# Four self-attention stages rearranged: output one group later, no barrier behind the projections, rotation from PSUM, norms with tokens in partitions

## The edit

- Output: the output projection of group G-1 is issued behind the turns of group G, not before them. The turns of a group wait for the additions of two groups back. ScalarE takes the exponentials of the next group behind the copies of this group's turned probabilities, not before them.
- No barrier behind the projections: engines wait on semaphores for what they use (each weight, each block of queries). The masks of a block of queries follow that block; the bias matmuls of the first scores are issued before the wait for the masks.
- First exponentials: they stand behind the first pair of value copies, not all four.
- Layer 1: VectorE adds the bias and multiplies by cosine or sine in one instruction from PSUM, in blocks of 512 columns; GpSimd only adds the two parts. The scale of the queries goes into the mask.
- Layer 2: values are projected right behind the keys. Squares, on VectorE, are the stationary operand of matmuls against a 128x8 head mask, which leaves norms with tokens in partitions (128x256 in all). Root, sum and reciprocal act on that; the ratio is widened by two products and spread back by matmuls with the identity.
- Layer 3: the latent projections go first, the products of weights after them, and a barrier inside is replaced by waits.

```diff
@@ loop of self_attention, TensorE
-            if G and i < 2:
-                pe.wait_ge(*st.at('x_added', 2 * (G - 1) + i + 1))
+            if G == 0 and i < 2:
+                pe.wait_ge(*st.at('values', 2 * (i + 1)))
+            if G >= 2 and i < 2:
+                pe.wait_ge(*st.at('x_added', 2 * (G - 2) + i + 1))
...
         scores(0)
-        values()
+        if L != 2:
+            values()
         for G in range(GROUPS):
             if G + 1 < GROUPS:
                 scores(G + 1)
-            if G:
-                out(G - 1)
             for i in range(4):
                 turn(G, i)
                 if i:
                     weighted(G, i - 1)
             weighted(G, 3)
+            if G:
+                out(G - 1)
         out(GROUPS - 1)
@@ ScalarE
+        masks = cst['pairmask'] if q_scale == 1.0 else q_masks
+        for g in range(C):
+            for n in range(2):
+                a.wait_ge(*q_done(2 * g + n))
                 for h in range(2):
                     a.activation(qm[:, g, 8 * n:8 * n + 8, h, :], ...
-                                 ACT.Copy, scale=cst['pairmask'][:, h:h + 1]).then_inc(st['q_masked'], 1)
+                                 ACT.Copy, scale=masks[:, h:h + 1]).then_inc(st['q_masked'], 1)
+        if L == 0:
+            project_act(k, st, kt, (2, 3), 'k_mm', 'k_out')
...
+        if L != 2:
+            values_out(0)
         exponentials(0)
+        if L != 2:
+            for n in range(1, T // 2):
+                values_out(n)
         for G in range(GROUPS):
-            if G + 1 < GROUPS:
-                exponentials(G + 1)
             for i in range(4):
...
                 a.copy(pt[i % 2][:], ps[:, TURN + i % 2, :]).then_inc(st['pt'], 1)
+            if G + 1 < GROUPS:
+                exponentials(G + 1)
             a.wait_ge(*st.at('so_mm', 4 * (G + 1)))
@@ rotated (layer 1), VectorE and GpSimd
+        for i, (x, n, m, cols) in enumerate(blocks):
+            v.wait_ge(*st.at('rot_mm', i + 1))
...
+            for u, (o, col, by) in enumerate(((x[:, m, cols], 'b' + n, 'cosine'), (swapped[i % 4][:], 'b' + n + 's', 'sine'))):
+                v.scalar_tensor_tensor(by_batch(o), by_batch(ps[:, 2 * (i % 4) + u, :]), k.col(name + col)[:, m:m + 1],
+                                       cst[by][:].unsqueeze(1).broadcast_to([P, 8, S]), ALU.add, ALU.mult).then_inc(st['rot_parts'], 1)
...
+            p.wait_ge(*st.at('rot_parts', 2 * (i + 1)))
+            p.tensor_tensor(x[:, m, cols], x[:, m, cols], swapped[i % 4][:], ALU.add).then_inc(st['rot_sum'], 1)
@@ silu_normed (layer 2), TensorE then VectorE
+        for t in range(T):
+            pe.wait_ge(*st.at('silu', t // 2 + 1))
+            for c in range(C):
+                mm = pe.matmul(ps[:, t // 2, (t % 2) * D:(t % 2 + 1) * D], k.XNT[:, c, t * P:(t + 1) * P], w['Wv'][:, c, :],
...
+        for i in range(len(blocks)):
+            pe.wait_ge(*st.at('squares', i + 1))
+            for u in range(4):
+                t = 4 * (i % 2) + u
+                mm = pe.matmul(ps[:, NORMS, (4 * t + i // 2) * 8:(4 * t + i // 2 + 1) * 8], sq[:, i, u * P:(u + 1) * P], headsel[:],
...
+        for i in range(len(blocks)):
+            pe.wait_ge(*st.at('ratio', 3 + i // 4))
+            for u in range(4):
+                t = 4 * (i % 2) + u
+                mm = pe.matmul(ps[:, i, u * P:(u + 1) * P], wide[:, t, i // 2, :], k.cst['ident'][:], start=True, stop=True)
...
+        v.wait_ge(*st.at('norm', 1))
+        v.tensor_scalar(ratio[:], norm[:], 1e-6, None, ALU.add).then_inc(st['ratio'], 1)
...
+        v.reciprocal(ratio[:], ratio[:]).then_inc(st['ratio'], 1)
...
+            v.tensor_tensor(wide[:, :, 2 * i:2 * i + 2, :].rearrange("p t c (e d) -> p t (c e) d", d=HD), ratio_x, norm_x,
+                            ALU.mult).then_inc(st['ratio'], 1)
+        for i, (x, n, m, cols) in enumerate(blocks):
+            v.wait_ge(*st.at('spread', i + 1))
+            v.scalar_tensor_tensor(x[:, m, cols], ps[:, i, :], k.col(name + n)[:, m:m + 1], x[:, m, cols], ALU.mult,
+                                   ALU.mult).then_inc(st['by_norm'], 1)
```

More of the change, by code:

```diff
@@ L903, in self_attention @@
     row = name + 'bo' in BIAS_ROWS
-    headblk = st.tile("headblk", [P, P]) if L == 2 else None
-    n_loads = 1 + len(w) + (L == 2)
+    headsel = st.tile("headsel", [P, H // 2]) if L == 2 else None
     OUTS = 4 if L == 1 else 2
@@ L910, in begin_sp @@
         for n, tile in w.items():
-            sp.dma_start(tile[:], by_rows(dram[name + n])).then_inc(st['weights'], 16)
-        sp.dma_start(bias[:], dram[table]).then_inc(st['weights'], 16)
+            sp.dma_start(tile[:], by_rows(dram[name + n])).then_inc(st['in_' + n], 16)
         if L == 2:
-            sp.dma_start(headblk[:], dram['c_headblk']).then_inc(st['weights'], 16)
+            sp.dma_start(headsel[:], dram['c_headmask']).then_inc(st['in_headsel'], 16)
+        sp.dma_start(bias[:], dram[table]).then_inc(st['in_table'], 16)
         if row:
@@ L919, in begin_pe @@
         layernorm_pe(k, st, xn)
-        nc.tensor.wait_ge(*st.at('weights', 16 * n_loads))
         nc.tensor.wait_ge(*st.at('xnt', T // 2))
@@ L926, in begin_pool @@
         p.tensor_copy(ident_r[:], cst['ident'][:])
-        p.wait_ge(*st.at('weights', 16 * n_loads))
-        p.tensor_copy(bias_parts[0][:], bias[:]).then_inc(st['table_hi'], 1)
+        p.wait_ge(*st.at('in_table', 16))
+        p.tensor_copy(bias_parts[0][:], bias[:]).then_inc(st['table_parts'], 1)
         if L == 0:
-            p.wait_ge(*st.at('table_hi', 1))
-            p.tensor_tensor(bias_parts[1][:], bias[:], bias_parts[0][:].bitcast(F32), ALU.subtract)
+            p.wait_ge(*st.at('table_parts', 1))
+            p.tensor_tensor(bias_parts[1][:], bias[:], bias_parts[0][:].bitcast(F32), ALU.subtract).then_inc(st['table_parts'], 1)
     begin_sp()
@@ L937, in self_attention @@
     begin_pool()
-    st.made(zeroed=1, table_hi=1)
     if row:
@@ L941, in self_attention @@
         st.made(row=16)
-    st.made(weights=16 * n_loads)
+    st.made(zeroed=1, table_parts=len(bias_parts), in_table=16, **{'in_' + n: 16 for n in w})
+    if L == 2:
+        st.made(in_headsel=16)
     bv, src = None, XNT
     wv, wo = w.get('Wv'), w.get('Wo')
+    q_scale, own = 1.0, ()
     if L == 0:
+        nc.tensor.wait_ge(*st.at('in_Wq', 16))
         project_pe(k, st, w['Wq'], XNT, (0, 1), 'q_mm', 'q_out')
+        nc.tensor.wait_ge(*st.at('in_Wk', 16))
         project_pe(k, st, w['Wk'], XNT, (2, 3), 'k_mm', 'k_out')
         project_dve(k, st, qt, (0, 1), 'q_mm', 'q_out', scale)
-        project_act(k, st, kt, (2, 3), 'k_mm', 'k_out')
         st.made(q_mm=4, q_out=4, k_mm=4, k_out=4)
+        q_done, k_done, own = (lambda i: st.at('q_out', i + 1)), st.at('k_out', 4), ('q_mm', 'q_out', 'k_mm', 'k_out')
     elif L == 1:
-        rotated(k, st, name, w, qt, kt, scale)
-        bv = k.col(name + 'bv')
+        rotated(k, st, name, w, qt, kt)
+        bv, q_scale = k.col(name + 'bv'), scale
+        q_done, k_done, own = (lambda i: st.at('rot_sum', i + 1)), st.at('rot_sum', 8), ('rot_mm', 'rot_parts', 'rot_sum')
     elif L == 2:
-        silu_normed(k, st, name, w, qt, kt, headblk)
+        silu_normed(k, st, name, w, qt, kt, headsel, vals)
+        q_done, k_done = (lambda i: st.at('by_norm', i + 1)), st.at('by_norm', 8)
+        own = ('silu_mm', 'silu', 'squares', 'norm_mm', 'norm', 'ratio', 'spread', 'by_norm')
     else:
@@ L959, in self_attention @@
         wo = None
-    nc.all_engine_barrier()
+        q_done, k_done = (lambda i: st.at('q_out', i + 1)), st.at('k_out', 4)
+        own = ('uq_mm', 'uq_out', 'uv_mm', 'uv_out', 'uk_mm', 'uk_out', 'lat_mm', 'lat_out', 'ckv_mm', 'ckv_out', 'q_mm',
+               'q_out', 'k_mm', 'k_out')
     nsrc = wv.shape[1]
@@ L967, in self_attention @@
     smax = [st.tile(f"smax{u}", [P, ROWS, 2 * UNITS]) for u in range(2)]
+    q_masks = st.tile("q_masks", [P, 2])
     total = [st.tile(f"total{u}", [P, ROWS, 2 * UNITS]) for u in range(2)]
@@ L981, in scores @@
             else:
-                pe.wait_ge(*st.at('q_masked', 4 * C))
+                pe.wait_ge(*st.at('table_parts', len(bias_parts)))
+                pe.wait_ge(*q_done(3))
+                pe.wait_ge(*k_done)
             for r in range(ROWS):
@@ L986, in scores @@
                     pe.matmul(ps[:, r, :].rearrange("p (a n) -> p a n", a=2), ident_r[:], row, start=(i == 0), stop=False)
+            if G == 0:
+                pe.wait_ge(*st.at('q_masked', 4 * C))
             for a in range(2):
@@ L997, in values @@
         def values():
+            if L < 2:
+                pe.wait_ge(*st.at('in_Wv', 16))
             for t in range(T):
@@ L1021, in weighted @@
             if i == 0:
-                pe.wait_ge(*(st.at('ot', OUTS * G) if G else st.at('values', 2 * T // 2)))
+                pe.wait_ge(*(st.at('ot', OUTS * G) if G else st.at('values', T)))
             for h in range(2):
@@ L1034, in out @@
```

(154 more changed lines are left out.)

## The computation

```python
x = x + _L0_attn_ref(_layernorm(x), ...)   # likewise L1, L2, L3

# L0: no biases, ALiBi table (causal) on the scores
q, k, v = split(x @ w_in.T)
out = softmax(q @ k.T / sqrt(16) + alibi) @ v @ w_out.T

# L1: grouped keys and values, rotary positions, causal
q = rope(x @ Wq + bq); k = rope(repeat(x @ Wk + bk)); v = repeat(x @ Wv + bv)
out = softmax(causal(q @ k.T / sqrt(16))) @ v @ Wo + bo

# L2: silu, norms of every head taken out and put back, causal
q, k, v = silu(x @ Wq.T), silu(x @ Wk.T), silu(x @ Wv.T)
r_q, r_k = norm(q, axis=-1), norm(k, axis=-1)          # of each head
scores = (q / (r_q + 1e-6)) @ (k / (r_k + 1e-6)).T * (r_q * q_scale) * (r_k * k_scale).T
out = softmax(causal(scores)) @ v @ Wo.T

# L3: latent keys and values, causal
c_kv = x @ W_dkv.T
q = x @ W_dq.T @ W_uq.T
k_eff = W_dq.T @ W_uq.T @ W_uk; v_eff = W_uv.T @ W_o.T
out = softmax(causal(q_heads @ k_eff @ c_kv.T / sqrt(16))) @ c_kv @ v_eff
```

## The kernel as it stood

| | |
|---|---|
| median of 3 runs | 4396.65 us (4395.05 to 4397.58) |
| profiled execution | 4396.63 us, span 4395.3 us |
| mean granted clock of TensorE | 0.923 of full speed |
| PE busy | 3875.9 us (88%) |
| DVE busy | 2843.5 us (65%) |
| ACT busy | 2145.3 us (49%) |
| POOL busy | 1628.9 us (37%) |

### Its profile

How to read it: one execution, slowest core, us unless ns; L and a number is a source line. 1 busy time by engine, 2 the same in 40 slices (tenths; PEclk the granted TensorE clock), 3 DMA queues, 4 the chain that set the end, 5 groups by cost and what they waited for, 6 DMA issues and landing times. The chain is left out here.

```text
span 4395.3 us, 101979 instructions
## 1 busy us (share of the span) xinstructions
PE 3875.9 (88%) x42716; PEld 3199.2 (73%) x42716; DVE 2843.5 (65%) x7250; ACT 2145.3 (49%) x2954; POOL 1628.9 (37%) x1663
## 2 busy tenths in 40 slices
PE   8999999655999999868899999956797999999766
PEld 6888888424888888547688888835795888888556
DVE  6777777476777777632577777764345777777534
ACT  4555555343555555231355455523563555555334
POOL 3443442201333232210465565521683332322137
PEclk9999999777999999976899999977898999999878
DMA  3211213001111111000211111100552111110025
GB/s 90 62 54 51 61 50 96 15 22 45 35 36 42 32 42 28 18 20 1 75 50 61 50 50 62 32 12 5 194 189 75 39 39 35 43 32 24 12 89 177
DMA packets 125592, 235.96 MB, mean 54 GB/s; under 512 B 9792, under 2 KB 114768, under 8 KB 121296
## 3 DMA queue, kind: packets, MB, share of 16 engines
q1 hardware_dynamic: 117744, 172.40, 13.3%
q0 software_dynamic: 7392, 57.06, 3.6%
HBM read 208.45 MB, written 20.97 MB: 52 GB/s over the span
## 5 line engine op out<-in xcount | busy, mean ns | idle before, releaser
L599 ACT COPY prob_t<-ps 128x1024 f32<-128x1024 f32 x512 | 518.0, 1012 | 1181.8 <-PE ps L486 1181.8
L486 PE MATMUL ps<-c_ident,prob 128*128 128x128 f32 (+1 forms) x6656 | 921.7, 280 | 12.5 <-ACT prob L737 10.6
L486 PEld LDWEIGHTS ps<-c_ident,prob 128*128 128x128 f32 (+1 forms) x6656 | 712.6, 141 | 205.0 <-issue 183.3
L737 ACT ACTIVATE prob<-prob,nmx 128x1601 f32<-128x1601 f32 x512 | 828.7, 1625 | 1.2 <-DVE nmx L650 1.1
L502 PE MATMUL ps<-ctx,wk 128*128 128x400 f32 (+1 forms) x3072 | 689.0, 360 | 26.0 <-DVE vals L609 18.3
L516 PE MATMUL ps<-wv,ctx 128*128 128x256 f32 x4992 | 704.9, 289 | 3.7 <-DVE vals L609 3.1
L516 PEld LDWEIGHTS ps<-wv,ctx 128*128 128x128 f32 x4992 | 618.4, 185 | 17.3 <-DVE vals L609 4.0
L641 DVE CUSTOM_DVE_ANT_0 prob<-ps,mk 128x400 f32<-128x400 f32 (+2 forms) x1024 | 526.2, 570 | 103.7 <-PE ps L474 99.2
L644 DVE TENSOR_SCALAR_CACHE_REDUCE prob<-ps 128x400 f32<-128x400 f32 (+2 forms) x1024 | 526.1, 570 | 85.6 <-PE ps L474 80.3
L599 DVE COPY prob_t<-ps 128x1024 f32<-128x1024 f32 (+1 forms) x384 | 402.4, 1048 | 270.2 <-PE ps L486 270.2
L502 PEld LDWEIGHTS ps<-ctx,wk 128*128 128x128 f32 x3072 | 535.3, 191 | 44.5 <-DVE vals L609 32.8
(11 more groups left out here) (342 smaller groups left out, 4430.6 us busy)
## 6 DMA issues: line engine op xcount, KB each, us to landing
raw_ctx<-in_ctx_t SPq DMA_DIRECT2D x120, 400.0 KB, 3.3
raw_ctx<-in_ctx_t SPq DMA_DIRECT2D x60, 402.0 KB, 5.2
raw_ctx<-in_ctx_t SPq DMA_DIRECT2D x60, 399.0 KB, 3.3
mk<-in_mask_f SPq DMA_DIRECT2D x32, 400.2 KB, 5.5
mk<-in_mask_i SPq DMA_DIRECT2D x16, 800.5 KB, 4.4
sorted<-zeros SPq DMA_DIRECT2D x2, 3840.0 KB, 20.5
rows<-sorted SPq DMA_DIRECT2D x30, 256.0 KB, 9.0
done<-done SPq DMA_DIRECT2D x30, 256.0 KB, 2.3
```

Source lines behind the costliest of these rows:

```text
L486: mm = pe.transpose(ps[0:w, turn_bank(u, i) + a, r * P:(r + 1) * P], prob[u % 2][:, r, x * P:x * P + w], cst['ident'][:])
L599: copy(prob_t[0:w, ring(u, i), 0:nb, :], ps[0:w, turn_bank(u, i):turn_bank(u, i) + nb, :]).then_inc(st[sem], 1)
L737: a.activation(prob[h % 2][:, r, :], prob[h % 2][:, r, :], ACT.Exp, bias=nmx[:, r:r + 1], accum_out=den[h % 2][:, r:r + 1]).then_inc(st['e ...
```

## Measured

The kernel now needs 3.5% less time.

The changed kernel takes 4244.61 us (median of 4 runs, 4241.74 to 4246.81) against 4397.11 us for the kernel before. The ratio is 0.9652, with a 95% interval of 0.9636 to 0.9669.

A forecast was written before the change was run, and what follows sets the result against it. Self-attention stages stand between barriers on one core, so the kernel loses whatever length a stage loses. Terms 22 + 7 + 30 + 18 + 8 + 40 = 125 us, less 10 for new waits, gave 4282 us, range 4260 to 4308.

The forecast's parts named there:

- The other terms: Terms outside the group loop: layer 2 norms 22 us and values 7, layer 1 rotary 30, layer 0 masks 18, layers 1 and 3 8.
- new waits: Allowance for waits that the change itself would bring, place not named: they should take back 10 us of the 125.
- The group loop: Self-attention loop, all layers: output one group later removes TensorE's 6.11 us wait for X, twice per layer; about 10 us each, 40 in all.
- a risk: Group loop: exponentials behind the copies put sums and scaling in series; 16 groups lose 8 us each, about 4410 us; slower 0.02.
- ahead of the first scores: Layer 0: warmer clock of the first scores, counted with masks under the projections and earlier exponentials, about 18 us together.
- Rotation in layer 1: Layer 1 rotary: fused rotation of each block behind its matmuls ends near 1845, with masks no longer following; 30 us.
- Norms of layer 2: Layer 2, last silu to first scores: norms with tokens in partitions end near 2950 against 2971.4; 22 us.
- 7 for the values: Layer 2: V leaves its place ahead of the first exponentials; 7 us.
- Masks and first exponentials: Layer 0: masks under projections, warmer clock, earlier exponentials, about 18 us; layers 1 and 3: earlier exponentials and barrier, about 4 each.

## Afterwards

### Why the forecast had the direction and fell short of the gain

The main cause of the measured outcome is the new order of the loop over groups, and its size is what the forecast had wrong by half. The change saves 152.5 us. With the loop alone put back as it was (output projection ahead of the turns, the next group's exponentials ahead of the copies) the kernel takes 4325.2 us, against 4244.6: the loop is worth 80.5 us. The forecast gave it 10 us a layer, 40 in all. The other terms came to 73 us by the traces, where 85 were summed. These figures already hold whatever new waits there are, for which the forecast took back 10 us.

- **The group loop, forecast 40 us, measured 80.5.** The step that failed was to price the loop by one wait. TensorE stood 6.11 us before a turn, twice in each layer, for an addition to X; I took 10 of these 12.2 us as the gain and put the rest of the loop at nothing. In the traces before and after, TensorE's idle time in the four loops fell by 56.1 us (82.4 to 26.3), and its busy time for the same matmuls by another 19.7 us (142.5 to 122.7), because it ran at a higher clock. The idle time holds more than the waits for X (52.6 us over all layers): the waits for ScalarE's copies fell from 17.5 to 7.1 us. The wait for X was the visible end of a series. The turns of a group could not begin until VectorE had done the maxima and sums of the next group, and VectorE's next maxima stood behind the end of these turns, so the two engines worked one after the other. Two middle groups of layer 2 took 34.4 us, with TensorE busy 21.5 and VectorE 17.8; after the change they take 19.3 us, with both busy about 17 us. What the order of a loop can give back is read from such busy times against its period, and not from its longest wait.
- **The two parts of the loop change need each other.** With the output one group later, but the exponentials still ahead of the copies, the kernel takes 4312.1 us: 13 us better than the old loop, of the 80.5. The wait for X is gone (52.6 us over all layers become 0.9), and TensorE waits for ScalarE's copies in its place (23.4 us become 65.0), because in ScalarE's program order the exponentials stand first, and these need the next group's maxima. The late exponentials with the early output were not run, since by the code they would wait in a circle. The forecast spoke of the exponentials as a risk, that behind the copies they would put sums and scaling in series. It was the other way: ahead of the copies they were the series.
- **The clock, a part of the loop that the forecast priced only ahead of the first scores.** In the old loop TensorE's granted clock was 0.78 over the middle groups of layer 2, a mix of its two levels of 1.2 and 2.4 GHz: 1.00 in the output projection ahead of a wait of 6.11 us, and 0.53 in the 3.5 us behind it. In the changed loop it is 1.00. With the old loop and added matmuls in those waits the kernel took 7.2 us less than with the old loop alone. The ranges of the two overlap by 1.1 us; in the traces the four loops take 10.3 us less. In layer 2 the clock was then 0.99, and two middle groups still took 31.6 us, so the series is the larger part. The Trainium skill, page "TensorE: Matmul & The Clock Gate", section "HAM oscillation — how this bites in real kernels", describes a loop that waits once in every pass, there for a DMA, and starts every pass at the lower clock. By that, the old loop's turns would run slow in each group behind its wait, and the trace agrees: a turn of four transposes took 1.11 us there and 0.66 us with TensorE kept busy.
- **Rotation in layer 1, forecast 30 us, measured 19.4.** The mechanism was right: VectorE adds the bias and multiplies in one pass of 0.75 us from PSUM, and only 2.9 us of rotation lie behind the last matmul. The size was wrong, since I counted 19 us of projections where there are 27.7 us (1792.5 to 1820.2). These now bound the stage, whatever the rotation costs.
- **Norms of layer 2, forecast 22 us and 7 for the values, measured 25.0 and 4.8.** This held. From the last silu to the first scores it is 19.8 us less. The squares' matmuls took 8.76 us (about 6 forecast), the root, reciprocal and products 6.9 us together (7) and the spread 9.89 (9). The rest of the 25.0 is 2.6 us of scores at a higher clock and 2.6 us ahead of the last silu, most of it in the projections of the queries (9.27 us before, 7.13 after). That last part is luck and not the change's: in three later runs with the same front it was absent, and the stretch to the first maxima took 59.7 us, and not 57.1, against 82.1 before. So a stage's figure from one trace can be off by some 2 us.
- **Masks and first exponentials.** Layer 0 gained 14.0 us (18 forecast), layers 1 and 3 together 9.6 us beside the rotation (8). With a barrier behind the projections again the kernel takes 4264.0 us, 19.4 us more, so the overlap of the 5.0 us of masks in three layers, with the clock that it keeps up, is a real part of the gain.

About 3 us of the 152 lie outside the four stages and are not accounted for.

### What to carry to other kernels

In a pipelined loop, set the period against the busy time of each engine before pricing a wait. Where no engine is near full, stages stand in series, and a new order can give back up to the period less the fullest engine. Take TensorE's busy time for this at the clock at which it will then run: here 34.4 less 21.5 us is 12.9, but some 15 us came, since 4.3 of the 21.5 us went with the lower clock. Then follow every engine's own order of instructions through the same pass: one that issues the next item's work ahead of this item's can put a new wait where another engine's new order took one away, as here, and then the two orders have to change together. Count the matmuls that stay before saying where a fused step will end.

### What the runs showed of the hardware that was not expected

- Matmuls with 8 moving columns were no cheaper than with 128. In the changed kernel's layer 2, records of 128x8 and of 128x128, each with a stationary operand of 128x128 that changes with every matmul of two records, both start 111 ns apart where the granted clock is 1.00 and 213 ns apart where it is 0.50. (The groups' means, 8.76 and 9.89 us for 64 records, differ because the clock did, 0.81 and 0.73.) That the load of the stationary operand sets this price is argued from the two, and not shown by a run.
- Adding matmuls whose result nobody reads made the old loop faster, by 7.2 us in the median and 10.3 us in the loops of the traces. It did so in three layers; in the fourth, where they ended 2.3 us before the wait did, it gained 0.1 us.
- A scalar_tensor_tensor on VectorE that reads PSUM, a bias column and a broadcast table took 0.75 us for 512 columns, the same as the plain copy with bias that it replaced (0.751 us for the swapped tile of the kernel before).
